# Rows of the context on GpSimd's queue instead of SyncE's

## The edit

The rows of the context are issued by GpSimd after it has built its constants. It first waits for the first part of columns 2 and issues the first part of the rows of pair 0; before the rest of each pair it waits for the first part of the second columns of the next pair. SyncE's queue keeps the columns and weights; without the rows in it their order is also another: the first expert's weights (`load_first`) stand behind columns 4 and 5, and columns 6 and 7 are issued one batch after the other.

```diff
--- before.py
+++ after.py
@@ -293,13 +293,6 @@
                     sp.wait_ge(score_ps, SB * ((b - TSLOTS) // 2 + 1))
                 load_ring(b, ctx_t[b], part)
 
-            def load_rows(b, part):
-                if b >= NSLOTS:
-
-                    sp.wait_ge(pv_ps, (b - NSLOTS) // 2 + 1)
-                c = slice(part * GC * D, (part + 1) * GC * D)
-                sp.dma_start(rows[b % NSLOTS][:, c], ctx_n[b, :, c]).then_inc(rows_in[b % NSLOTS][part], 16)
-
             def load_weight_rows(e):
                 one = w32T[e:e + 1, :].rearrange("r (a t) -> r a t", a=1).broadcast_to([1, P, TOK])
                 sp.dma_start(wbs[e], one).then_inc(wb_in[e - 2], 16)
@@ -326,33 +319,18 @@
 
             for part in range(2):
                 load_columns(2, part)
-            load_rows(0, 0)
-            load_rows(1, 0)
-            load_rows(0, 1)
-            load_first()
             for part in range(2):
                 load_columns(3, part)
             sp.dma_start(wp[:, 3, :, :], wproj[:, 3]).then_inc(wo_in, 16)
             sp.dma_start(rws[:, :, :], rw).then_inc(rw_in, 16)
-            for b, part in ((1, 1), (0, 2), (1, 2)):
-                load_rows(b, part)
-
             for b in (4, 5):
                 for part in range(2):
                     load_columns(b, part)
-            for part in range(SB):
-                for b in (2, 3):
-                    load_rows(b, part)
-            for part in range(2):
-                for b in (6, 7):
+            load_first()
+            for b in (6, 7):
+                for part in range(2):
                     load_columns(b, part)
-            for part in range(SB):
-                for b in (4, 5):
-                    load_rows(b, part)
             load_expert(1, 0)
-            for part in range(SB):
-                for b in (6, 7):
-                    load_rows(b, part)
             load_expert(1, 1)
             for e in range(2, TSLOTS + 1):
                 for part in range(2):
@@ -394,6 +372,25 @@
                 made(pool.affine_select(out=self32, in_=self32, compare_op=ALU.not_equal, fill=1.0, base=-part * E,
                                         pattern=[[-1, E], [0, P]], channel_multiplier=1))
             assert built[0] == CONSTS
+
+            def load_rows(b, part):
+                if b >= NSLOTS:
+
+                    pool.wait_ge(pv_ps, (b - NSLOTS) // 2 + 1)
+                c = slice(part * GC * D, (part + 1) * GC * D)
+                pool.dma_start(rows[b % NSLOTS][:, c], ctx_n[b, :, c]).then_inc(rows_in[b % NSLOTS][part], 16)
+
+            def load_pair(pair, parts):
+                for part in parts:
+                    for b in (2 * pair, 2 * pair + 1):
+                        load_rows(b, part)
+
+            ring_arrived(pool, 2, 0)
+            load_pair(0, (0,))
+            for pair in range(PAIRS):
+                if pair < PAIRS - 1:
+                    ring_arrived(pool, 2 * pair + 3, 0)
+                load_pair(pair, range(1 if pair == 0 else 0, SB))
 
         @block.scalar
         def _(act):
```

## The program it belongs to

```python
x = x + xattn(layernorm(x), ctx, ctx, wq, wk, wv, wo)   # x: (8, 56, 256), ctx: (8, 1500, 256)
#   scores = q @ concat(ctx, k_new).T / 16; attn = softmax(scores)
#   out = (attn @ concat(ctx, v_new)) @ wo.T
h = layernorm(x)
probs = softmax(h @ router_w.T)                         # 8 experts, kept up to a sum of 0.9
for e in range(8):
    out = out + (silu(h @ gate_w[e].T) * (h @ up_w[e].T)) @ down_w[e].T * w[:, e:e + 1]
x = x + out
```

## The kernel as it stood

| | before |
|---|---|
| time, median of 3 (lowest to highest) | 208.39 us (208.35 to 208.45) |
| the profiled execution: its time, its span | 208.38 us, 206.8 us |
| TensorE matmul busy | 200.3 us (97%) |
| VectorE / ScalarE / GpSimd busy | 131.2 / 86.4 / 4.8 us |
| moved by the transfers | 41.01 MB, mean 198 GB/s |
| TensorE's waits for other engines | 1.9 us |

### Profiler output for the unedited kernel

The page is one execution under the profiler, slowest core; times in us unless marked ns, Lnnn a source line. Parts: engine busy times, 40 slices in busy tenths (PEclk is TensorE's granted clock), DMA queues, the critical chain, the costliest instruction groups (busy, mean ns, idle before and its releaser), DMA issues.

```text
span 206.8 us, 3330 instructions
## 1 busy us (share of the span) xinstructions
PE 200.3 (97%) x1209; PEld 164.0 (79%) x1209; DVE 131.2 (63%) x297; ACT 86.4 (42%) x180; POOL 4.8 (2%) x15
## 2 busy tenths in 40 slices
PE   7999989999999999999999999999999999999991
PEld 7973645736646768899899999999999999999990
DVE  0832343536836856877648787877878787877542
ACT  2020251714605364683445454536363635453330
POOL 7200000000000000000000000000000000000000
PEclk9999999999999999999999999999999999999998
DMA  6999999999999998000889394492798600000003
GB/s 203 408 419 409 417 403 419 409 408 409 418 408 410 413 412 362 10 5 0 27 169 190 53 287 22 130 207 12 215 131 27 25 0 3 2 0 0 3 0 89
DMA packets 9983, 41.01 MB, mean 198 GB/s; under 512 B 1216, under 2 KB 2432, under 8 KB 9968
## 3 DMA queue, kind: packets, MB, share of 16 engines
q1 hardware_dynamic: 9728, 40.58, 63.6%
q10 hardware_dynamic: 240, 0.23, 0.4%
HBM read 38.97 MB, written 0.46 MB: 191 GB/s over the span
## 4 chain that ended last, share of the span: by engine, by line
PE 96%; DVE 1%; issue 0%; POOL 0%; DVEq 0%; POOLq 0%
PE scores L885 30%; PE ptb L921 18%; PE ob L971 10%; PE scores L1001 10%; PE ob L885 8%; PE tail L825 4%; PE ptb L817 2%; PE mb L960 2%; PE ptb L849 2%; PE scores L817 2%; PE tail L1020 1%; PE ob L982 1%; PE mb L841 1%; PE ptb L834 1%; PE ob L841 1%; PE ptb L933 1%
## 5 line engine op out<-in xcount | busy, mean ns | idle before, releaser
L477 ACT CAST hhi<-rows 128x448 fp32r<-128x448 f32 (+1 forms) x33 | 18.2, 555 | 51.2 <-DVE rows L748 44.8
L754 DVE TENSOR_TENSOR hlo<-rows,hhi 128x448 fp32r<-128x448 f32 (+1 forms) x33 | 20.1, 611 | 21.1 <-ACT hhi L477 21.1
L885 PE MATMUL scores<-x2hi,whi 128*128 128x448 f32 (+1 forms) x116 | 30.5, 344 | 0.1
L885 PE MATMUL scores<-x2hi,wlo 128*128 128x448 f32 (+1 forms) x116 | 29.9, 338 | 0.0
L885 PE MATMUL scores<-x2lo,whi 128*128 128x448 f32 (+1 forms) x116 | 29.7, 338 | 0.0
L654 DVE TENSOR_TENSOR wlo<-ring,whi 128x768 fp32r<-128x768 f32 x28 | 26.7, 957 | 2.6
L921 PE MATMUL ptb<-hhi,whi 128*128 128x448 f32 (+1 forms) x70 | 24.1, 344 | 0.0
L921 PE MATMUL ptb<-hhi,wlo 128*128 128x448 f32 (+1 forms) x70 | 24.0, 343 | 0.0
L921 PE MATMUL ptb<-hlo,whi 128*128 128x448 f32 (+1 forms) x70 | 23.8, 340 | 0.0
L405 ACT CAST whi<-ring 128x768 fp32r<-128x768 f32 x28 | 23.2, 831 | 0.0
L885 PEld LDWEIGHTS scores<-x2hi,whi 128*128 128x128 f32 x116 | 20.3, 188 | 2.0 <-issue 0.9
(11 more groups left out here) (173 smaller groups left out, 256.9 us busy)
## 6 DMA issues: line engine op xcount, KB each, us to landing
rows<-ctx_n SPq DMA_DIRECT2D x24, 512.0 KB, 12.7
ring<-wffn SPq DMA_DIRECT2D x14, 768.0 KB, 13.2
ring<-ctx_t SPq DMA_DIRECT2D x8, 1000.0 KB, 9.4
ring<-ctx_t SPq DMA_DIRECT2D x8, 500.0 KB, 7.3
first<-wffn SPq DMA_DIRECT2D x2, 768.0 KB, 19.2
rows<-w32T SPq DMA_DIRECT2D x6, 224.0 KB, 11.1
wp<-wproj SPq DMA_DIRECT2D x1, 768.0 KB, 5.5
x<-xp SPq DMA_DIRECT2D x1, 448.0 KB, 4.0
```

The costliest lines, as they stand in the source:

```text
L477: act.copy(hhi[b % 2][:, t], hid[b % 2][:, t]).then_inc(hhi_done, 1)
L754: dve.tensor_tensor(hlo[b % 2][:, t], hid[b % 2][:, t], hhi[b % 2][:, t].bitcast(F32), ALU.subtract).then_inc(hlo_done, 1)
L885: ins = mm(dst, w[k], xx[:, k, t], start=n == 0, stop=n == 3 * KD - 1)
```

## Expected

The prediction took TensorE to bound the kernel, with transfers just ahead of it and only their order keeping them off the path. It summed 208.4 + 8.5, and 0.5 for the clock, to 217.3 us, range 213.5 to 223.

## On the chip

New time over old: 1.0678, so slower.

The changed kernel takes 222.62 us (median of 4 runs, 221.45 to 223.56), the kernel before 208.37 us (208.22 to 208.45). The ratio is 1.0678, 95% interval 1.0658 to 1.0698: 14.25 us slower. The profiled execution took 222.23 us with a span of 220.4 us, 13.6 us more than before.

A forecast was written before the change was run, and what follows sets the result against it.

The forecast's parts named there:

- its two causes: Transfer order: first expert's weights queue behind columns 5; rows share bandwidth with columns, and with experts that formerly came behind.
- 8.5: Term for the whole kernel: the middle and end delays overlapping, 8.5 us added to 208.4.
- 32.7 MB: At the end: rows, columns and three experts are 32.7 MB; with the pause the last land near 85 us.
- The stall in the middle: Before the third pair's scores: late first expert's weights put TensorE near 48 us, a stall of 6 to 7 us.
- The lower clock: After the stall: a lower clock may add a little, 0.5 us.
- The end: Last third of the rows, formerly read from about 76.4 us: 8 to 9 us later, the last transfers landing near 85.
- the first is contained in the second: The stall before the third pair's scores and the last rows' delay of 8 to 9 us overlap, not add.
- The pause in the transfers: Between columns 0 to 2 done by 19 us and columns 3 not issued before 20.5: about 3 us.
- The way to the other side: Rows' queue gets little bandwidth, weights land before 39 us, rows' slack takes the rest; time stays 208.4; same 5%.

## Afterwards

### Why the prediction was right in direction and in its two causes, and 5 us short

The prediction was 217.3 us in a range of 213.5 to 223; the time measured is 222.62 us, inside the range, near its upper end, with one run at 223.56. The bound of 223 is worked out from no term, so that the time lies inside says little for the sum, which forecast 8.9 us of a loss of 14.25. Two slips in it are small: its terms, 208.4, 8.5 and 0.5, add up to 217.4; and its 32.7 MB for rows, columns and three experts are right only with the first expert's weights and the first inputs counted too, 1.6 and 1.5 MB.

**Main cause.** The order in which transfers come changed, and the kernel has no room for that: before the change the transfers run at about 410 GB/s until 82 us, and TensorE reads the last rows of the context at 78. Two parts of the change were each isolated. The first expert's weights, issued behind columns 5 instead of ahead of columns 3, cost 8.7 us when that line alone is moved in the old kernel (217.05 against 208.32 us), and moving it back in the changed kernel returns 6.1 us (222.62 to 216.47); it is less there because other waits come forward, 2.0 us for the rows of the first pair instead of 0.4, and because the clock then drops after a later wait. The rows, which shared the bandwidth with the weights of experts 1 to 3 instead of going ahead of them, cost 5.5 us: with all of those weights but their first part held until the last rows had landed, the changed kernel took 217.13 us. With both undone it took 211.01 us, so the two add up. The last 2.7 us are mostly TensorE's waits for the rows of the first pair (2.6 us with both undone), which GpSimd issues only when columns 3 have landed.

**The stall in the middle** was said to be 6 to 7 us, with the weights landing near 45 us and TensorE resuming near 48. The trace shows a wait of 6.1 us, the cast starting at 44.48 and the transposes at 48.01. This step was right to about half a microsecond. Its share due to the second queue was given no number, and it is small: with all loads on one queue and only this line moved, the weights landed 0.9 us earlier, and TensorE's wait was the same 6.1 us.

**The lower clock** was given 0.5 us. The scores after the stall took 7.22 us instead of 5.18, so 2.0 us, with a granted clock of 0.50 from 46 to 52 us, its lower level. The Trainium skill, in "TensorE: Matmul & The Clock Gate", section "Part 1: The HAM clock gate", describes these two levels and says that idleness brings the lower one; the trace agrees, 1.00 while TensorE was busy before the stall and 0.50 from its last 2 us on.

**The end** was where the sum failed. The step that failed was that the last rows land near 85 us and that "the first is contained in the second": the stall in the middle would be hidden in the lateness of the last rows, 8 to 9 us. The last rows landed at 89.9 us, and the last third of the weighted sum began at 90.06 instead of 76.4, 13.6 us late. TensorE was already 9.0 us late when the scores of the third pair ended (55.90 instead of 46.94), and three waits for the last rows, 4.2 us together, came on top. The pause in the transfers had been counted once, at about 3 us. From the bandwidth in stretches of 4 us it is 4.0 us between 16 and 28 us (shortfalls of 121, 157 and 130 GB/s under 412, over 4 us each, are 1.6 MB) and another 2.1 us between 52 and 60 us (66 and 148 GB/s short, 0.86 MB). That second pause is the stall come back: the scores of the third pair ended at 55.90 instead of 46.94 us, the columns of batch 7 wait for them, and the rows behind wait for those columns, so the transfers ran dry. The stall was thus not hidden by the late end but delayed the end, and taking it away alone returned 6.1 us, where the prediction's overlap would have returned little. The plateau of the transfers ended near 88.2 us instead of 82.2, so 6 us later and not 3; about 1.7 us more lie between the fall of the bandwidth near 88.2 us and the landing of the last rows at 89.9, which the sum left out.

**Two queues in flight** do not lose bandwidth here. With the first expert's weights moved back and rows and columns on two queues, every stretch of 4 us from 16 to 80 us shows 405 to 422 GB/s, and the kernel before 395 to 423. The Trainium skill, in "DMA: Bandwidth & Descriptors", section "Issuing engines are not separate DMA queues", says that transfers started by different engines run on the same 16 engines and interleave. The traces agree: the total stays, and in the changed kernel rows and experts' weights land in turn, the rows 3.2 us apart at 78.92, 82.08 and 85.24 us, where they land about 1.3 us apart once those weights are held. The loss is in who comes first, as the 5.5 us show that came back when the experts' weights were held.

**The way to the other side**, that the rows' queue would get little of the bandwidth and the weights land before 39 us, did not come: they landed at 44.46. It could hardly have come: columns 5, issued at 33.67 us, and the first half of the weights behind them are 2.3 MB, which by an estimate at 0.41 MB per us take until 39.3 us even with nothing else in flight.

**What stays open**: with the first weights early, two parts of the first rows at once, and columns 6 and 7 and the experts held behind rows, the kernel took 210.79 us with GpSimd still issuing the rows, 2.4 us over the kernel before. Waits for columns (1.7 us) and rows (0.6 us) are nearly as long. Whether they come from the sharing and the waits between the queues or from a price of GpSimd's issue as such was not isolated. Nor is it shown by which columns, 6 or 7, the rows of the second pair were delayed when two parts of the first rows were issued at once.

### What to carry to other kernels

When transfers run at full rate through a stage, one queue in program order is also a priority list: in the kernel before, each transfer of the attention landed after the one issued ahead of it. Moving part of it to a second queue gives that list up, and late data that is needed last then shares with data that is needed later still; waits on landings can put an order back, though here the best such kernel stayed 2.4 us behind. Look in the diff for a load that silently changes its place behind a wait: here one such line cost 8.7 us alone, and 6.1 of the 14.25 us beside the rest of the change. And where a stall delays the issue of later transfers, do not let it vanish in a later bound: ask whether it moves that bound.

### What the runs showed of the hardware

A clock step followed the stall: behind the wait of 6.1 us, from 42 to 48 us, it stretched 24 matmuls of the scores from 5.18 to 7.22 us. With that wait gone it came at 76 to 84 us instead, behind waits for rows, at a granted clock of 0.50, and cost 3.3 us (16 matmuls of the weighted sum took 2.92 us instead of 1.87).

Taking 2.6 us of waits away near 36 to 40 us, by issuing two parts of the first rows at once, made the kernel slower, from 211.01 us to between 212.44 and 215.52. An earlier free slot let columns compete with rows that then took 13.9 us to land; with columns 6 and 7 held behind those rows the kernel took 210.79 us. The runs with the early waits gone also spread over 3.1 us, against 0.3 us before.

GpSimd was busy for 527 to 692 ns with each of the 24 transfers of rows that it issued, 12.7 us in all; for SyncE one such issue took 432 ns in the median.
